# A convolution and feed-forward block on one core: the orders of all engines set anew, and six of eight columns normalised on ScalarE

**Profiler page.** One profiled execution on the slowest core, in us unless ns is written; L12 is line 12 of the kernel. 1 busy time (PEld: TensorE's weight loads), 2 busy tenths in 40 slices (PEclk: granted clock), 3 DMA queues, 4 the chain that ended last, 5 costly groups with the idle time before them and its releaser, 6 DMA issues.

```text
span 3971.4 us, 87474 instructions
## 1 busy us (share of the span) xinstructions
PE 3161.4 (80%) x24902; PEld 2497.4 (63%) x24902; DVE 3606.2 (91%) x12635; ACT 2923.8 (74%) x6204; POOL 1719.5 (43%) x915
## 2 busy tenths in 40 slices
PE   4588888878887888878888888887888888889977
PEld 3476666666666666666666666666666666667744
DVE  6559999989999999989999999999999999999998
ACT  5457777777777777777777777777777777777665
POOL 0004444444444444444444444444444444445555
PEclk9999999999999999999999999999999999999955
DMA  5565666666666666666666666666666666665533
GB/s 178 172 184 173 187 190 187 188 176 185 184 189 181 188 187 179 188 182 184 186 188 186 185 188 183 189 184 186 187 185 187 186 195 193 190 182 173 164 107 91
DMA packets 277355, 714.63 MB, mean 180 GB/s; under 512 B 34809, under 2 KB 34914, under 8 KB 276834
## 3 DMA queue, kind: packets, MB, share of 16 engines
q1 hardware_dynamic: 271394, 694.12, 59.6%
q10 hardware_dynamic: 5440, 14.45, 1.1%
HBM read 539.84 MB, written 168.59 MB: 178 GB/s over the span
## 4 chain that ended last, share of the span: by engine, by line
PE 55%; ACT 32%; issue 7%; DMA 4%; DVE 1%; ACTq 1%; SPq 0%; POOLq 0%; DVEq 0%
PE conv_ps L384 34%; ACT images L474 14%; PE hid_ps L349 13%; ACT hid L453 9%; PE y_ps L362 8%; ACT xt L445 4%; ACT y L461 4%; DMA band_ring<-bands 2%; DMA xn<-in_x 1%; ACTq L173 1%; DVE stats L596 0%; DVE images L577 0%; PE xt_ps L336 0%; SPq L272 0%; ACT images L484 0%
## 5 line engine op out<-in xcount | busy, mean ns | idle before, releaser
L384 PE MATMUL conv_ps<-images,band_ring 112*112 112x222 f32 (+1 forms) x9216 | 2062.5, 363 | 516.0 <-ACT xt L445 391.2
L384 PEld LDWEIGHTS conv_ps<-images,band_ring 112*112 112x112 f32 x9216 | 1567.0, 179 | 807.6 <-issue 566.1
L453 ACT ACTIVATE hid<-hid_ps 128x896 f16<-128x896 f32 x1344 | 1225.4, 912 | 507.1 <-PE hid_ps L349 507.1
L234 POOL TENSOR_TENSOR xf<-xf,images 112x768 f32<-112x768 f32 x448 | 979.9, 2187 | 1245.8 <-DVE hid L585 895.9
L240 POOL TENSOR_TENSOR xf<-xf,y 112x768 f32<-112x768 f32 x448 | 736.3, 1644 | 1001.9 <-DVE y L616 1000.4
L640 DVE SCALAR_TENSOR_TENSOR xq<-xf,stats,xt_ps 112x96 fp8e5<-112x96 f32 x3584 | 844.3, 310 | 0.0
L362 PE MATMUL y_ps<-w2t,hid 128*128 128x96 f16 x10752 | 635.0, 211 | 173.2 <-ACT y L461 172.2
L362 PEld LDWEIGHTS y_ps<-w2t,hid 128*128 128x128 f16 x10752 | 554.7, 100 | 328.8 <-ACT y L461 213.4
L474 ACT ACTIVATE images<-xn,neg_mean,rstd 112x96 f32<-112x96 f32 x1792 | 722.9, 544 | 19.8 <-DVE neg_mean L632 19.8
L349 PE MATMUL hid_ps<-xt,w1t 96*128 96x448 fp8e5 x2688 | 696.5, 369 | 27.6 <-ACT xt L445 19.4
L461 ACT ACTIVATE y<-y_ps 112x384 f16<-112x384 f32 x896 | 443.2, 495 | 366.9 <-PE y_ps L362 365.3
(11 more groups left out here) (50 smaller groups left out, 597.1 us busy)
## 6 DMA issues: line engine op xcount, KB each, us to landing
band_ring<-bands SPq DMA_DIRECT2D x768, 294.0 KB, 5.2
xn<-in_x SPq DMA_DIRECT2D x448, 336.0 KB, 3.5
xf<-in_x SPq DMA_DIRECT2D x448, 336.0 KB, 4.8
out<-xf SPq DMA_DIRECT2D x448, 336.0 KB, 3.9
bands<-images ACTq DMA_DIRECT2D x4, 3528.0 KB, 15.2
xf<-in_L_ffn_W SPq DMA_DIRECT2D x2, 144.0 KB, 3.0
xf<-in_L_conv_kernel SPq DMA_DIRECT2D x3, 3.4 KB
xf<-in_L_ffn_b SPq DMA_DIRECT2D x1, 42.0 KB, 3.4
```

The costliest lines, as they stand in the source:

```text
L234: pool.tensor_tensor(x2, x2, images[:, b, i, :, cols].rearrange("p c w -> p w c"), ALU.add).then_inc(with_conv, 1)
L384: mm = pe.matmul(dst[:, :, lo:hi], band_ring[:, n % BAND_RING, PAIR * dx + i, :], images[:, m % 2, :, ch, lo + dx - 1:hi + dx - 1], start= ...
L453: nc.scalar.activation(hid[:, c % 2, TOK * j:TOK * (j + 1)].rearrange("p (u n) -> p u n", u=2), hid_ps[:, k, :, 0:HALF * H], ACT.Identity) ...
```

**Starting point.**

- time, median of 3: 3966.97 us (3966.25 to 3972.7)
- the profiled execution: 3973.12 us, span 3971.4 us
- busy in the span: PE 3161.4 us (80%), DVE 3606.2 (91%), ACT 2923.8 (74%), POOL 1719.5 (43%)
- chain that ended last: PE 55%, ACT 32%, issue 7%, DMA 4%, DVE 1%
- mean granted clock of TensorE: 0.966

**Reference program.**

```python
def reference(x, L0_conv_kernel, L0_ffn_W1, L0_ffn_b1, L0_ffn_W2, L0_ffn_b2):
    # x is (32, 112, 112, 96) float32; conv kernel (3, 3, 1, 96); W1 (384, 96), W2 (96, 384)
    def _L0_conv_ref(x, kernel):          # depthwise, plus its input
        y = jax.lax.conv_general_dilated(x, kernel, window_strides=(1, 1), padding='SAME', dimension_numbers=('NHWC', 'HWIO', 'NHWC'), feature_group_count=CH)
        return y + x
    q_mul = lambda x: _float_quantize(x, 5, 2)     # operands of the products: 8-bit floats
    q_acc = lambda x: _float_quantize(x, 5, 10)    # results: 16-bit floats
    def _qlinear(x, W, b):
        y = q_acc(jnp.einsum('bsk,nk->bsn', q_mul(x), q_mul(W)))
        return q_acc(y + q_mul(b))
    def _L0_ffn_ref(x, W1, b1, W2, b2):
        h = jax.nn.relu(_qlinear(x, W1, b1))
        return _qlinear(h, W2, b2)
    # _ln_c, _ln_t: (v - mean) / sqrt(var + eps) over the 96 channels, eps 1e-6 and 1e-5
    x = x + _L0_conv_ref(_ln_c(x), L0_conv_kernel)
    t = _to_tokens(x)
    t = t + _L0_ffn_ref(_ln_t(t), L0_ffn_W1, L0_ffn_b1, L0_ffn_W2, L0_ffn_b2)
    return _from_tokens(t, x)
```

**Patch.**

`ACT_COLS` goes from 4 to 6, so ACT normalises six columns of a chunk and DVE two. The lists of all engines are written anew, with a distance of its own for each operation. With c the number of a step (the scaling of chunk c is in it), PE transposes chunk c-1 and runs its first product, and runs the second product of chunk c-2; DVE adds the biases of chunk c-2 and rounds it, adds the last bias to c-3, and takes statistics for c+1; GpSimd adds the residual of chunk c-3 behind DVE's last bias, and then the convolution to chunk c+2, where it did them in the other order. The statistics, roots and reciprocals of the two normalisations have separate semaphores. On ACT the normalisation is split around a save of the convolution.

```diff
-ACT_COLS = 4
+ACT_COLS = 6
...
-        FFN_AT = UNIT
-        CONV_AT = -2
-        NORM_AT = -UNIT - 2
-        LOOP_AT = FFN_AT + 4
+        CONV_AT = -UNIT - 1
+        NORM_AT = -LOOP - 2
+        LOOP_AT = 5
         TOTAL = B * CHUNKS
-        LAST = max(0, (TOTAL + NORM_AT - 2 - LOOP_AT) // LOOP)
-        END = FFN_AT + TOTAL + 4
+        LAST = max(0, (TOTAL - LOOP - 4 - LOOP_AT) // LOOP)
+        END = TOTAL + 3
...
-                def add_conv(r, c, t):
-
-                    e = c + 2 - FFN_AT
+                def add_conv(r, e):
                     b, i, cols = chunk_at(e)
                     if e % UNIT == 0:
                         wait(pool, conv_saved, GROUPS * (2 * r + e // UNIT + 1))
-
-                    if ffn_in(t - 1):
-                        wait(pool, hid_biased, J * (LOOP * r + c - FFN_AT))
                     pool.wait_ge(xf_in[e % FFN_RING], dma_count(r, e, FFN_RING))
                     x2 = xf[0:H, e % FFN_RING]
                     pool.tensor_tensor(x2, x2, images[:, b, i, :, cols].rearrange("p c w -> p w c"), ALU.add).then_inc(with_conv, 1)
 
-                def add_ffn(r, c):
-                    e = c - FFN_AT
+                def add_ffn(r, e):
                     wait(pool, y_biased, LOOP * r + e + 1)
                     res = xf[0:H, e % FFN_RING]
-                    pool.tensor_tensor(res, res, y[:, c % 2], ALU.add).then_inc(summed, CW)
+                    pool.tensor_tensor(res, res, y[:, e % 2], ALU.add).then_inc(summed, CW)
 
                 def step(r, c, t):
+
+                    if ffn_in(t - 3):
+                        add_ffn(r, c - 3)
                     if ffn_in(t + 2):
-                        add_conv(r, c, t)
-                    if ffn_in(t - 2):
-                        add_ffn(r, c - 2)
+                        add_conv(r, c + 2)
...
+                def load_xf(r, e):
+                    sp.dma_start(xf[0:H, e % FFN_RING], chunk_of(x, r, e)).then_inc(xf_in[e % FFN_RING], 16)
+
+                def store(r, e):
+                    wait(sp, summed, CW * (LOOP * r + e + 1))
+                    sp.dma_start(chunk_of(out, r, e), xf[0:H, e % FFN_RING]).then_inc(x_out[e % FFN_RING], 16)
+
+                def load_xn(r, n):
+                    for s in normed:
+                        wait(sp, s, LOOP * r + n - NORM_RING + 1)
+                    sp.dma_start(xn[:, n % NORM_RING], chunk_of(x, r, n)).then_inc(xn_in[n % NORM_RING], 16)
+
+                def load_bands(r, c, t):
+                    for ch in conv_channels(t):
                         if ch % PAIR == 0:
-                            n = GROUPS * ((c + 1 - CONV_AT) // UNIT) + ch // PAIR
+                            n = GROUPS * ((c - CONV_AT) // UNIT) + ch // PAIR
                             wait(sp, conv_mm, 2 * GROUPS * r + n - BAND_RING + 1)
                             sp.dma_start(band_ring[:, n % BAND_RING], bands[ch // PAIR]) \
                                 .then_inc(band_in[n % BAND_RING], 16)
 
-                for c in range(NORM_AT - 1, LOOP_AT):
-                    if c == CONV_AT - 1:
+                def step(r, c, t):
+                    if ffn_in(t + 3):
+                        wait(sp, x_out[(c + 3) % FFN_RING], dma_count(r, c + 3 - FFN_RING, FFN_RING))
+                    if ffn_in(t - 3):
+                        store(r, c - 3)
+                    if ffn_in(t + 3):
+                        load_xf(r, c + 3)
+                    if norm_in(t + 3):
+                        load_xn(r, c + 3 + LOOP)
+                    if t + 2 == CONV_AT:
                         for s in bands_out:
                             sp.wait_ge(s, 16)
-                    step(0, c, c)
-                if LAST:
-                    with sp.Fori(0, LAST) as r:
-                        for c in range(LOOP_AT, LOOP_AT + LOOP):
-                            step(r, c, c)
-                for c in range(LOOP_AT, END - LOOP * LAST):
-                    step(LAST, c, LOOP * LAST + c)
+                    load_bands(r, c + 2, t + 2)
...
+                def ffn1_may_start(r, e):
+
+                    wait(pe, xt_copied, LOOP * r + e + 1)
+                    wait(pe, hid_cast, J * (LOOP * r + e))
+
+                def ffn1_may_end(r, e):
+                    wait(pe, hid_cast, J * (LOOP * r + e) + J - 2)
...
                 def step(r, c, t):
-                    now, before = ffn_in(t), ffn_in(t - 1)
                     for n in setups(c, t):
                         build(n)
-                    if now:
-                        to_channels(r, c)
-                    convs(r, c, t, 0, 1, (lambda: ffn1_free(r, c, 0)) if now else None)
-                    if now:
-                        ffn1(r, c, 0)
-                        ffn1(r, c, 1)
-                    convs(r, c, t, 1, 3, (lambda: ffn1_free(r, c, 2)) if now else None)
-                    if now:
-                        ffn1(r, c, 2)
-                    if before:
-                        ffn2(r, c - 1, 0)
+                    if ffn_in(t - 1):
+                        to_channels(r, c - 1)
+                    convs(r, c, t, 1, 3, (lambda: ffn1_may_start(r, c - 1)) if ffn_in(t - 1) else None)
+                    if ffn_in(t - 1):
+                        ffn1(r, c - 1, 0)
                     convs(r, c, t, 3, C)
-                    if before:
-                        ffn2(r, c - 1, 1)
+                    if ffn_in(t - 2):
+                        ffn2(r, c - 2, 0, (lambda: ffn1_may_end(r, c - 1)) if ffn_in(t - 1) else None)
+                    elif ffn_in(t - 1):
+                        ffn1_may_end(r, c - 1)
+                    if ffn_in(t - 1):
+                        ffn1(r, c - 1, 1)
+                        ffn1(r, c - 1, 2)
+                    convs(r, c + 1, t + 1, 0, 1)
+                    if ffn_in(t - 2):
+                        ffn2(r, c - 2, 1)
...
+                def root_t(r, e):
+                    wait(act, stats_t_done, LOOP * r + e + 1)
+                    nc.scalar.activation(std[:, e % 2, 0, :], stats[:, e % 2, 0, :, 2], ACT.Sqrt,
+                                         bias=eps[:, 0:1], scale=1.0 / C).then_inc(std_t_done, 1)
+
+                def root_c(r, n):
+                    wait(act, stats_c_done, LOOP * r + n + 1)
+                    nc.scalar.activation(std[:, n % 2, 1, :], stats[:, n % 2, 1, :, 2], ACT.Sqrt,
+                                         bias=eps[:, 1:2], scale=1.0 / C).then_inc(std_c_done, 1)
 
                 def step(r, c, t):
-                    now, before, norm = ffn_in(t), ffn_in(t - 1), norm_in(t)
                     for n in setups(c, t):
                         if n % 2:
                             build(n)
                         if n % SETUPS == SETUPS - 1:
                             send(n // SETUPS)
-                    if now:
-                        copy_xt(r, c)
-                    save_conv(r, c - 1, t - 1, 3, C)
-                    if now:
-                        cast_hid(r, c, 0)
-                    if ffn_in(t + 1) or norm:
-                        deviation(r, c, t)
+                    if ffn_in(t - 3):
+                        cast_y(r, c - 3, 1)
+                    if ffn_in(t - 1):
+                        copy_xt(r, c - 1)
+                    if norm_in(t + 1):
+                        normalise(r, c + 1 + LOOP, 0, ACT_COLS // 2)
                     save_conv(r, c, t, 0, 1)
-                    if now:
-                        cast_hid(r, c, 1)
-                    save_conv(r, c, t, 1, 3)
-                    if before:
-                        cast_y(r, c - 1, 0)
-                    if now:
-                        cast_hid(r, c, 2)
-                    if norm:
-                        normalise(r, c)
-                    if before:
-                        cast_y(r, c - 1, 1)
+                    if norm_in(t + 1):
+                        normalise(r, c + 1 + LOOP, ACT_COLS // 2, ACT_COLS)
+                    if ffn_in(t - 1):
+                        cast_hid(r, c - 1, 0)
+                    save_conv(r, c, t, 1, 2)
+                    save_conv(r, c, t, 3, C)
+                    if ffn_in(t + 1):
+                        root_t(r, c + 1)
+                    save_conv(r, c, t, 2, 3)
+                    if ffn_in(t - 2):
+                        cast_y(r, c - 2, 0)
+                    if norm_in(t + 2):
+                        root_c(r, c + 2 + LOOP)
+                    if ffn_in(t - 1):
+                        cast_hid(r, c - 1, 1)
+                        cast_hid(r, c - 1, 2)
...
+                def statistics_t(r, e):
+                    wait(dve, with_conv, LOOP * r + e + 1)
+                    wait(dve, xq_done, LOOP * r + e - 1)
+                    moments(0, e, xf[0:H, e % FFN_RING]).then_inc(stats_t_done, 1)
+
+                def statistics_c(r, n):
+                    for s in normed:
+                        wait(dve, s, LOOP * r + n - 1)
```

(164 more changed lines are left out.)

74 lines of the change are left out of this document (12 added, 62 removed).

**Estimate beforehand.** The prediction took DVE to bound the steady stage at about 8.4 us a chunk; at 7.5 to 7.6 us, 390 chunks gain 0.8 us each, about 310 us, plus 0 to 15 elsewhere: 3650 us, range 3560 to 3790.

**After the run.** The edit saved 12.5% of the run time.

| | before | after |
|---|---|---|
| time, median | 3969.84 us of 4 runs (3966.25 to 3972.96) | 3473.12 us of 4 runs (3472.95 to 3478.05) |
| ratio | | 0.8752, 95% interval 0.8737 to 0.8767 |
| busy in the span | PE 80%, DVE 91%, ACT 74%, POOL 43% | PE 88%, DVE 93%, ACT 92%, POOL 55% |
| mean granted clock | 0.966 | 0.976 |

The first fence has, of the kernel after, the stretch that answers to the earlier trace rows (busy us of PE, PEld, DVE, ACT and POOL, granted clock, DMA share, GB/s), and the groups of lines in the same stretch that answer to the earlier trace rows: busy us, mean ns of one, idle before.

The account below looks back on a forecast made before the run.

Parts of the forecast that it names:

- DVE sets the pace: Steady stage before the change: DVE, busy 7.8 us a chunk against about 6.8 on PE and 6.4 on ACT, sets about 8.4 us.
- That the waits would go: Steady stage: DVE's 0.5 us a chunk waiting for ACT's root should go, as roots are consumed well behind the statistics.
- VectorE's term: Steady stage: two of four columns leave DVE, 0.54 us a chunk, leaving it about 7.3 us.
- ScalarE's term: Steady stage: two more columns cost ACT 0.81 us a chunk, leaving it with about 7.2 us.
- The allowance for stalls: Steady stage: two engines this full can't both avoid stalls, so a chunk takes 7.5 to 7.6 us, not about 7.3.
- The start and the last 58 chunks: Outside the steady stage: the first 58 steps and the two stages behind it give 0 to 15 us together.
- The way to a slower kernel: Residual's add, released right ahead of DVE's rounding, holds it up 1 us a chunk: 8.6 us, about 4050 us; slower 0.09.

**Why the forecast went the right way and missed the size.**

**The main cause.** In the old order a loop of waits between TensorE and ScalarE set the pace, and the new order breaks it: with its lists alone, and ScalarE's four columns kept, the time fell from 3971 to 3587 us. This is one round of it, from the chain of the kernel before (start us, us, what):

```profile
2008.10 0.32 ACT y L461
2008.42 0.43 ACT xt L445
2008.85 0.12 issue
2008.97 0.62 PE conv_ps L384 x2
2009.60 0.76 PE hid_ps L349 x4
2010.36 2.26 PE conv_ps L384 x12
2012.61 0.38 PE hid_ps L349 x2
2012.99 0.53 PE y_ps L362 x12
...
2014.01 0.91 ACT hid L453
2014.92 0.56 ACT images L474 x2
...
2015.88 0.54 ACT images L474
2016.42 0.32 ACT y L461
```

It comes back to the cast of `y` after 8.32 us, close to the 8.40 us that a chunk takes on the mean, and no piece of it is VectorE's. ScalarE's four columns (`images`) stand inside it, between its last hidden cast and the copy of the next transpose, without which TensorE can't start the next product; while TensorE convolves, ScalarE waits. These are the two waits that close the loop, in 2000 to 3000 us of the kernel before (total us, times, longest):

```profile
ACT hid L453 <- PE hid_ps L349: 138.4, 119, 2.6
PE conv_ps L384 <- ACT xt L445: 121.7, 112, 1.4
```

Four runs show that the loop was the cause:
- With six columns on ScalarE in the old order, the kernel took 4755 us and not less than 3970: VectorE lost work, and ScalarE's two columns went into the loop (a round of 9.03 us where the clock was full, 0.71 more than before). TensorE's waits for the copy grew from 1.0 to 1.8 us a chunk, its granted clock was 0.87, and a chunk took 10.4 us on the mean.
- With ScalarE's four columns moved in the old order to where it waited for the first product, and SyncE's band loads put ahead of the load that then waited for them, it took 3764 us. With six columns in that place it took 3669 us. So two moves in lists and the columns give some 300 of the 497 us, with every other distance as it was. Which parts of the new order give the remaining 195 us was not tried one by one; 28 of them lie in the last 58 chunks, which take 392 us in every old order measured and 364 or 365 in the new one with four or six columns.
- With the new order and ScalarE's six columns put behind its first hidden cast, it took 3869 us instead of 3473, and ScalarE waited 1.17 us a chunk for that product again.

The new order alone, with four columns, took 3587 us: 384 us are the order's. The other 114 are the columns', and where the loop stands the same two columns cost time.

**"DVE sets the pace" was the step that failed.** The forecast took VectorE, the fullest engine (93% busy in the stretch), for the one that bounds the kernel before, and read its 0.5 us of idle time a chunk as a wait for a root asked for too late. The loop set that pace: with the two columns taken off VectorE and nothing else changed, its wait for the root grew from 0.5 to 2.3 us a chunk (59.4/119, then 219.1/96). The chain in the profile of the kernel before had shown it (PE 55%, ACT 32%, DVE 1%). The Trainium skill says, in "Perfetto Trace Analysis", section "Identifying the Most-Contended Engine", that the engine with the highest occupancy is the most contended one and is to be optimised first. Here that rule, taken by itself, would have led to taking columns from VectorE, and the 4755 us of that run contradict it; once the loop was gone, the same columns gained 95 us in the old order and 114 in the new.

**That the waits would go was right by luck.** The forecast took for granted that in the new order VectorE and ScalarE would both be nearly full. That was so, but its reason, roots consumed well behind the statistics, says nothing of the loop, which was what had to be broken. The new ScalarE list has the normalisation where TensorE convolves, and its wait for the first product fell from 138.4 to 2.6 us in 1000; that the forecast didn't use.

The terms below were mis-sized, and they add up to the miss in time.

**VectorE's term was too large: 7.3 us a chunk forecast, 975.91/140 or 6.97 measured.** It had been 932.83/119, or 7.84. The forecast took off 0.54 for two columns. Group by group (busy us over chunks):
- the columns, 129.3/119 to 84.9/140, gave 0.48 us;
- the rounding gave 0.17 us, which the forecast had not counted. In the kernel before it started in each chunk while GpSimd's add of the convolution was still running, and ended 0.72 us after it each time. In the kernel after no such add is running when it starts. This is its group in 2000 to 3000 us of the kernel before, 1022 ns where it is 851 after:

```profile
L591 DVE TENSOR_SCALAR hid<-hid 128x2688 uint16<-128x2688 int16 x119 | 121.6, 1022 | 0.0
```

- the other groups changed by 0.01 us in sum, but operations that follow each other without a wait overlap in the records. VectorE's groups add up to 8.54 us a chunk before and 7.90 after, its busy time to 7.84 and 6.97, so the overlap grew from 0.70 to 0.93 us. That is the last 0.23 us.

**ScalarE's term was too large in the same way: 7.2 forecast, 982.00/140 or 7.01 measured.** Two columns cost what was forecast (192.0/119/4 is 0.403 us for one, 338.3/140/6 is 0.403), but the overlap grew here too: ScalarE's groups add up to 7.28 us a chunk before and 8.10 after, its busy time to 6.43 and 7.01, so 0.24 us of the 0.81 were taken back. The Trainium skill states in "Perfetto Trace Analysis", section "Optimizing Scalar/DVE Operations", that part of a profiled latency overlaps with the next instruction; both traces agree.

**The allowance for stalls was too large.** The forecast added 0.2 to 0.3 us a chunk to the fuller engine; a chunk took 7.14 us (1000/140), so it was 7.14 less 7.01, or 0.13. Of VectorE's own waits the longest in sum is for the load of `xn`. These are that wait, a wait in SyncE's list, and the start of the chain's shares, all of 2000 to 3000 us of the kernel after:

```profile
DVE stats L602 <- DMA xn<-in_x: 18.3, 42, 1.3
...
SPq L269 <- POOL xf L236: 329.0, 103, 4.8
...
by line: DMA xn<-in_x 27.1%; DVE xq L639 14.8%; DVE stats L602 12.7%; POOL xf L236 10.0%; issue 7.9%; DVE hid L592 7.3%; DVE images L652 4.2%; DVE hid L597 3.3%; DVE y L619 2.5%; SPq L265 2.3%; SPq L269 1.6%; DVE rstd L630 1.0%; DVE neg_mea
```

So the new pace isn't VectorE's work alone. In many chunks the chain goes from VectorE's bias of `y` to GpSimd's add of the residual, to the store that waits for it in SyncE's list, to the load of `xn` behind that store, and back to VectorE's statistics. VectorE loses little by it, 18.3 us in 1000; no run took this path away.

Together the fuller engine's term and the allowance are the 0.4 us a chunk between the 7.55 forecast and the 7.14 measured, or about 160 us in 390 chunks; the forecast's 3650 us missed by 177. The start and the last 58 chunks gave some 26 us where 0 to 15 were allowed.

**The way to a slower kernel was real, and the order avoids it.** The forecast feared that the residual's add, released just ahead of the rounding, would hold the rounding up. In the kernel after, the rounding starts first and takes 851 ns, and the add, which starts 0.22 us later on the median, takes 2125 ns, against 1644 before. GpSimd has room for that (60% busy), but the add is on the path told above, so that its 0.5 us cost nothing isn't shown. With the bias of `y` only two operations earlier in VectorE's list, the add came first, the rounding took 2185 ns, and the kernel 4056 us. The Trainium skill ("SBUF — State Buffer", section "SBUF: two separate sides") says that a GpSimd operation and a VectorE operation in a two-port performance mode (or with two inputs in SBUF, where the GpSimd operation reads SBUF) take a shared pair of ports as an exclusive lock, that whichever starts first has it for the whole instruction, and that the other fully blocks. The traces agree in both directions. Behind the add, the rounding ends 0.72 us after it, a little less than the 0.85 us that it takes when it goes first. Behind the rounding, the add ends 1.50 us after it, a little less than its 1.64 us.

**What to carry to other kernels.**

The busiest engine isn't what bounds a kernel if the chain in the steady stage goes round between two others: follow one round of the chain, see that its length is the time of a tile, and put work that needs nothing of the other engine where one waits for it. Balance columns between engines only after that; the same two columns cost 784 us in the loop, with the fall of the clock that went with them, and gained 95 or 114 us outside it. And when an operation is moved, look at whatever waits for it in a list with other things behind it: a load that waited for the moved work held up the bands and turned a gain of 5% into a loss of 4%. In the kernel after, the same kind of list stands in the chain again: a load of `xn` behind a store that waits for GpSimd.

**What the runs showed of the hardware that was not expected.**

- Moving the bias of `y` ahead of two other biases in VectorE's list decided whether VectorE's rounding had to wait: the rounding took 851 ns ahead of GpSimd's add (2125 ns) and 2185 ns behind it (2081 ns). The add is long in both cases, against 1644 ns in the kernel before: in the second it started beside VectorE's two 16-bit biases and ended 1.50 us after them, as it ends 1.50 us after the rounding in the first. In the records a held operation is a long one; no idle time is shown.
- Longer waits of TensorE went with a lower granted clock, and then cost twice: with six columns in the loop of the old order a round was 9.03 us long at the full granted clock, a chunk 10.4 us on the mean at 0.87, and the convolution's products took 416 ns each, against 361 in the same stretch of the kernel before, at 0.99.
